# Splitting the PSUM of a causal attention stage anew: two score buffers and double banks for value products and projections

**Profiler page.** One profiled execution on the slowest core, in us unless ns is written; L12 is line 12 of the kernel. 1 busy time (PEld: TensorE's weight loads), 2 busy tenths in 40 slices (PEclk: granted clock), 3 DMA queues, 4 the chain that ended last, 5 costly groups with the idle time before them and its releaser, 6 DMA issues.

```text
span 4283.0 us, 50545 instructions; the slowest of 8 cores (4256.5 to 4283.0 us)
## 1 busy us (share of the span) xinstructions
PE 3967.4 (93%) x18792; PEld 1831.9 (43%) x18792; DVE 1042.8 (24%) x2303; ACT 820.0 (19%) x1581; POOL 335.0 (8%) x548
## 2 busy tenths in 40 slices
PE   3599788888885899999999999999999999999999
PEld 1244344444442344444444444444444444444444
DVE  3421477777775001010100000001010101000000
ACT  2223466665664000000000000000000000000000
POOL 1110100000000000000000000000000000000000
PEclk9799999999997999999999999999999999999999
DMA  7311455555544544444446556744444444566664
GB/s 173 108 40 20 92 105 102 110 106 100 104 99 102 108 79 74 74 79 79 75 73 137 101 94 116 150 84 75 74 79 79 75 74 78 111 118 118 114 99 88
DMA packets 397022, 403.48 MB, mean 94 GB/s; under 512 B 298608, under 2 KB 317168, under 8 KB 393968
## 3 DMA queue, kind: packets, MB, share of 16 engines
q0 software_dynamic: 69408, 240.74, 34.6%
q1 hardware_dynamic: 327376, 159.50, 14.9%
HBM read 536.03 MB, written 33.55 MB: 133 GB/s over the span
## 4 chain that ended last, share of the span: by engine, by line
PE 67%; DMA 0%; issue 0%; DVE 0%; DVEq 0%; POOLq 0%
PE pb L876 41%; PE pb L898 26%; DMA w<-wgu 0%; DVE xo L929 0%; DVEq L928 0%; DVEq L927 0%; POOLq L766 0%
## 5 line engine op out<-in xcount | busy, mean ns | idle before, releaser
L876 PE MATMUL pb<-act_sb,w 128*128 128x512 bf16 x8192 | 1770.7, 379 | 22.4 <-DMA w<-wgu 22.4
L876 PEld LDWEIGHTS pb<-act_sb,w 128*128 128x128 bf16 x8192 | 802.0, 98 | 990.6 <-issue 25.6
L898 PE MATMUL pb<-w,h_sb 128*128 128x512 bf16 x4096 | 885.0, 379 | 0.0
L898 PEld LDWEIGHTS pb<-w,h_sb 128*128 128x128 bf16 x4096 | 400.8, 98 | 483.3
L924 DVE TENSOR_TENSOR h_sb<-sil,pb 128x512 bf16<-128x512 f32 x256 | 176.1, 688 | 1627.8 <-PE pb L876 1627.8
L913 ACT ACTIVATE sil<-pb 128x512 f32<-128x512 f32 x256 | 152.8, 597 | 2160.3 <-PE pb L876 2160.3
L739 ACT ACTIVATE p<-sc,ebias,smr 128x1024 bf16<-128x1024 f32 (+7 forms) x384 | 367.2, 956 | 307.5 <-DVE ebias L698 238.3
L695 DVE TENSOR_REDUCE mx<-sc 128x1 f32<-128x1024 f32 (+7 forms) x384 | 348.7, 908 | 68.8 <-PE sc L626 55.9
L929 DVE TENSOR_TENSOR xo<-pb,xo 128x512 f32<-128x512 f32 x64 | 44.2, 691 | 1061.0 <-PE pb L898 1061.0
L823 POOL DMA_DIRECT2D w<-wgu x256 | 135.7, 531 | 1776.0 <-PE pb L876 1558.7
L640 PE MATMUL po<-pT,v 128*128 128x512 bf16 (+3 forms) x640 | 189.1, 379 | 76.2 <-ACT o_st L749 59.5
(11 more groups left out here) (97 smaller groups left out, 1684.0 us busy)
## 6 DMA issues: line engine op xcount, KB each, us to landing
w<-wgu POOLq DMA_DIRECT2D x256, 512.0 KB, 6.2
w<-wdn POOLq DMA_DIRECT2D x128, 512.0 KB, 7.2
x_t<-x SPq DMA_DIRECT2D x16, 1024.0 KB, 6.6
xo<-x SPq DMA_DIRECT2D x64, 256.0 KB, 5.6
w<-wo POOLq DMA_DIRECT2D x32, 512.0 KB, 6.2
out<-xo SPq DMA_DIRECT2D x64, 256.0 KB, 6.8
xnt_scr<-xnT SPq DMA_DIRECT2D x4, 2048.0 KB, 12.9
o_scr<-o_st SPq DMA_DIRECT2D x64, 128.0 KB, 2.1
```

Of the source, the lines that this page charges most:

```text
L876: mm = e.matmul(PS[2 * s + kind][:, :], w_sb[w % NW][:, ec * 128:(ec + 1) * 128], act_sb[:, ec * 1024 + half * 512:ec * 1024 + half * 512 ...
L898: mm = e.matmul(PS[tt][:, :], src[:, k * 1024 + tt * 128:k * 1024 + (tt + 1) * 128], w_sb[w % NW][:, q * 512:(q + 1) * 512], start=(c == 0 ...
```

**Timings so far.**

| what | before |
|---|---|
| median time of 3 runs | 4284.03 us (4283.37 to 4365.87) |
| the profiled execution's own time | 4284.59 us |
| its span, slowest core (all cores) | 4283.0 us (4256.5 to 4283.0) |
| TensorE busy | 3967.4 us, 93% |
| VectorE busy | 1042.8 us, 24% |
| ScalarE busy | 820.0 us, 19% |
| exponentials (L739), 384 | 367.2 us, mean 956 ns |
| maxima (L695), 384 | 348.7 us, mean 908 ns |
| value products (L640), 640 | 189.1 us, mean 379 ns |

**Computes.**

```python
# per core: x is [2048, 2048]; 16 heads, DN = 128, DR = 64, DV = 128, R = 512, QLR = 1536
xn = layernorm(x)
q_a = rmsnorm(xn @ w_q_a)                       # [2048, 1536]
q_nope, q_pe = split(q_a @ w_q_b)               # per head 128 and 64
ckv, k_pe = split(xn @ w_kv_a)                  # 512 and 64
ckv = rmsnorm(ckv); q_pe, k_pe = rope(q_pe), rope(k_pe)
scores = (q_nope . (ckv @ w_uk) + q_pe . k_pe) * (DN + DR) ** -0.5
attn = softmax(where(causal, scores, min))      # [16, 2048, 2048]
y = (attn @ (ckv @ w_uv)) @ w_o
x + y + (silu(xn @ gate) * (xn @ up)) @ down    # inner size 8192
```

**Modification.** The third score buffer is dropped, and its two banks become a second bank for value products and a second one for projections. Score piece q now uses buffer q % 2 and waits for the exponential of piece q - 2 (before: q % 3 and q - 3). Value block b uses bank b % 2 and waits for the copy-out of block b - 2 (before: b - 1). Projection k uses bank k % 2 and waits for the emptying of k - 2 (before: k - 1); the first 20 projections, ahead of all scores, used to rotate over three banks, two of them in score buffers, and now rotate over the two projection banks. The order of instructions on each engine stays.

```diff
-    SC = [ps(f"sc{i}", [128, 1024], F32) for i in range(3)]
-    PO = ps("po", [128, 512], F32)
-    PJ = ps("pj", [128, 512], F32)
+    SC = [ps(f"sc{i}", [128, 1024], F32) for i in range(2)]
+    PO = [ps(f"po{i}", [128, 512], F32) for i in range(2)]
+    PJ = [ps(f"pj{i}", [128, 512], F32) for i in range(2)]
...
-        return (PJ[:, :], SC[0][:, 0:512], SC[1][:, 0:512])[k % 3] if k < len(first) else PJ[:, :]
+        return PJ[k % 2][:, :]
...
-                if k >= len(first) + 1:
-                    wait_filled(e, groups[k - 1])
-                elif k == len(first):
-                    for u in range(k - 3, k):
-                        wait_filled(e, groups[u])
-                elif k >= 3:
-                    wait_filled(e, groups[k - 3])
+                if k >= 2:
+                    wait_filled(e, groups[k - 2])
...
-            if n == 0:
-                for g in first[-3:]:
-                    wait_filled(e, g)
...
-            if q >= 3:
-                e.wait_ge(exp_done, q - 2)
+            if q >= 2:
+                e.wait_ge(exp_done, q - 1)
...
-                if b > 0:
-                    e.wait_ge(pv_done, b)
+                if b > 1:
+                    e.wait_ge(pv_done, b - 1)
...
-                mm = e.matmul(PO[:, j0:512], V[(h // 2) % 2][:, kc * 256 + (h % 2) * 128:kc * 256 + (h % 2 + 1) * 128],
+                mm = e.matmul(PO[b % 2][:, j0:512], V[(h // 2) % 2][:, kc * 256 + (h % 2) * 128:kc * 256 + (h % 2 + 1) * 128],
```

More of the change, by code:

```diff
@@ L619, in scores @@
                 c1 = min(c0 + 512, k1)
-                out = SC[q % 3][:, c0 - k0:c1 - k0]
+                out = SC[q % 2][:, c0 - k0:c1 - k0]
                 last = c1 == (i + 1) * 128
@@ L625, in scores @@
                 if last:
-                    mm = e.matmul(SC[q % 3][:, c1 - 128 - k0:c1 - k0], t.ident[:, :], t.mask[:, :], start=False, stop=True)
+                    mm = e.matmul(SC[q % 2][:, c1 - 128 - k0:c1 - k0], t.ident[:, :], t.mask[:, :], start=False, stop=True)
             mm.then_inc(s_mm, 1)
@@ L694, in maximum @@
             e.wait_ge(s_mm, q + 1)
-            e.reduce_max(mx[n % 2][:, p:p + 1], SC[q % 3][:, 0:k1 - k0], AX.X).then_inc(pmax_done, 1)
+            e.reduce_max(mx[n % 2][:, p:p + 1], SC[q % 2][:, 0:k1 - k0], AX.X).then_inc(pmax_done, 1)
             e.wait_ge(pmax_done, q + 1)
@@ L738, in exponential @@
                 e.wait_ge(pT_in[n % 4], 16 * (n // 4))
-            e.activation(P[n % 4][:, k0:k1], SC[q % 3][:, 0:k1 - k0], AF.Exp, bias=ebias[n % 2][:, p:p + 1],
+            e.activation(P[n % 4][:, k0:k1], SC[q % 2][:, 0:k1 - k0], AF.Exp, bias=ebias[n % 2][:, p:p + 1],
                          scale=t.smr[:, i:i + 1], accum_out=sums[n % 4][:, p:p + 1]).then_inc(exp_done, 1)
@@ L748, in put_out @@
                 e.wait_ge(o_out[b % 2], 16 * (b // 2))
-            e.copy(o_st[b % 2][:, :], PO[:, :]).then_inc(pv_done, 1)
+            e.copy(o_st[b % 2][:, :], PO[b % 2][:, :]).then_inc(pv_done, 1)
         for g in first:
```

**Predicted.** No engine was taken as full in attention: in 56 us, TensorE works 48.4 us and VectorE 43.4 us. Costs of 29 us, less 43 us of waits and 5 us of clock, gave -19 us: 4265 us, range 4225 to 4310.

**After the run.** The edit cost 0.51% of the run time.

The changed kernel is slower by half a per cent: the ratio of its time to that of the kernel before is 1.0051, 95% interval 1.0031 to 1.007. All times in this text are medians of undisturbed executions (in some, of either kernel, the cores of one die or both ran at a lower clock): 4305.8 us for the changed kernel (4 executions, 4303.4 to 4306.7), 4283.4 us for the kernel before (9 executions, 4280.8 to 4284.1). The forecast was 4265 us, a gain.

A forecast was written before the change was run, and what follows sets the result against it.

The forecast's parts named there:

- The value products' second bank: Value products in attention: a second bank removes their 56.0 us wait for the copy-out; half, 28 us, counted as gain.
- The score loop: Score pieces in attention: each waits for the exponential of two pieces earlier; 0.1 us for each of 256 pieces, 26 us.
- The forecast's route to a slower kernel: Rows of two pieces: VectorE's queue adds 0.4 us in 128 rows, 51 us, removed waits only change name; 4325 us.
- The projections' second bank: Projections in attention: most waits for their bank go, an estimated 25 us in all; 15 us counted as gain.
- The start: First projections, ahead of all scores: they lose a bank, at a cost of 3 us.
- The clock: Granted clock in attention, 0.97 of full speed in one stretch: fewer long waits may give back 5 us, an estimate.

**Why the prediction was wrong.**

A head is worked on in 16 rows of 128 queries. Rows 8 to 15 have two pieces, a full one of 1024 keys and a second one with the rest (128 keys in row 8, 128 more in each row after it). For every piece TensorE forms the scores, VectorE takes the maximum and ScalarE the exponential, and only then is the score buffer free.

The main cause of the measured outcome is the lost third score buffer. With two score buffers in place of three, and nothing else changed, the kernel took 4324.5 us against 4283.4 us, 41 us more. The rest of the change gives back only 19 us of that, so it ends at 4305.8 us. The ladder, in medians; each line adds one part to the line above it:

```
kernel before                               4283.4
two score buffers in place of three         4324.5   +41.1
second bank for value products              4294.0   -30.5
second bank for projections                 4296.4    +2.4
first 20 projections on two banks, not 3    4305.8    +9.4
```

Point by point:

- **The value products' second bank: the size right, in part by luck.** The forecast took half of the 56 us wait, 28 us, since the copy-out that ended the wait stands behind an exponential for which the next score piece waits too. It measured 30.5 us, on top of two score buffers. There 46.2 us of waits for the bank went, and 29 us came back as waits for exponentials and transposes, which bears the mechanism out. The 17 us left are less than the gain; over attention the time lost to a lower granted clock (duration times one minus the clock) fell at the same time from 50.7 to 35.3 us, and a gain by the clock was a term of its own in the forecast.
- **The score loop: the mechanism right, the size wrong.** This is the step that failed. The forecast said that with two buffers "the loop just fits", as rows 8 to 15 came 4.0 to 4.4 us apart and the loop from a full piece's first matmul to the end of its exponential took 3.97 us, and it charged 0.1 us for each of 256 pieces, 26 us. Both were read from a stretch with rows 11 to 15 alone, and the loop from row 12, whose second piece has 640 keys. There the next row's full score piece began just when the exponential of the last one ended. But rows 8 and 9 of the kernel before took 2.72 and 3.67 us, less than the loop. Row 10 took 4.32 us, and there the loop itself is longer: in the one looked at, in the changed kernel, the exponential stood behind a projection's copy-out on ScalarE, and the loop came to 4.54 us.

  In rows 8, 9 and 10 the second piece has 128, 256 and 384 keys, and its maximum takes only 0.28 to 0.55 us. The third buffer let TensorE form the next full piece while the last one was still being read, so VectorE could go straight on. With two it must wait for score, maximum and exponential in turn, and the step from the short piece's maximum to the next full one rose from 0.62, 0.91 and 1.57 us to 2.18, 1.59 and 2.01 us: 2.7 us a head, 43 us in 16 heads.

  (In the changed kernel the other steps of a head together are 1.55 us shorter, mostly for the value waits that went.) When the short pieces of rows 8 to 11 (128 to 512 keys) got a bank of their own, beside two large buffers and two value banks, the three steps were back at 0.63, 0.91 and 1.57 us and the kernel took 4248.4 us, 45.6 us less than without that bank. The forecast's route to a slower kernel, 0.4 us more in all 128 rows of two pieces and 4325 us, had the right loop but spread the cost evenly; it sits in three of the eight rows. (Its own 51 us on 4284 us would have made 4335 us.)
- **The projections' second bank: wrong.** The forecast credited 15 us of an estimated 25 us of waits. With one bank for projections beside two score buffers and two value banks these waits were 30.3 us. They went with the second bank, but TensorE then stood at least as long for others: score waits rose by 30.3 us and transpose waits by 17.1 us. The time did not fall (4294.0 and 4296.4 us). By the Trainium skill, Perfetto Trace Analysis, section Matmuls, independent groups should rotate through banks so that a copy-out overlaps the next group's matmuls. The runs agree for the value products (30.5 us). For the projections the trace shows the overlap, as their waits are gone, but no gain from it; the likely reading is that the chain of scores, maxima and exponentials sets the pace around them.
- **The start: mis-sized.** The forecast took 3 us for the first 20 projections losing a bank; with that rotation over three banks put back alone the kernel was 9.4 us faster. The traces explain 4.3 us of that by TensorE's waits up to the first maximum: four times a product waits 1.5 to 1.9 us for three VectorE reads of its bank, where with three banks the waits at these places were 0.6 to 1.2 us, and the first pair of copies waits for a 1.28 us table load of ScalarE, now with only two banks to hide it (1.35 us of TensorE idle). The first maximum came 6.7 us later, but 2.2 us of this lie ahead of any use of the banks, in the wait for the first weights. What makes up the rest of the 9.4 us was not tested.
- **The clock: not priced.** 5 us was expected back from fewer long waits. (The clock of 0.97 that the forecast set beside its two value products was that of another stretch than theirs, 956 to 1012 us, not 1032.5 us.) Over attention, mean of the cores, the time lost to a lower granted clock went from 47.2 us before to 41.8 us after, so the clock did rise a little. No run changes the clock alone, so what this was worth stays open; each line of the ladder already holds its own share.

The sum that was forecast, 26 + 3 - 28 - 15 - 5 = -19 us, measured 41.1 + 9.4 - 30.5 + 2.4 = +22.4 us. Of the 41.4 us between them the projections' bank makes 17.4, the score loop 15.1, the start 6.4 and the clock, which has no line of its own in the measured sum, 5.0, less 2.5 for the value products. The right price for the loop alone would have given -4 us (-19 + 15), still a gain; with the projections' bank priced rightly too it is +13 us, the right direction.

**What to carry to other kernels.**

A rotating buffer's loop must be checked at the piece that has the least work beside it, not at a typical one: count what stands between the maxima of two pieces that share a buffer, for the shortest neighbour. When buffers are scarce, give small tiles a small buffer of their own rather than a turn in the large ones; here a 512-column bank for short pieces, two large buffers, two value banks and one bank for projections came to 4248.4 us against 4283.4 us with three equal ones. And a wait that a second bank removes is a gain only if the next wait in the same engine's order isn't for the same chain.

**What the runs showed of the hardware.**

ScalarE's first copy of attention is preceded by a table load of 1.28 us, and it held TensorE 1.35 us once the projections had only two banks; in the kernel before, with three, the same load took 1.28 us and no product waited there.
